# One wait added ahead of an adjacency load in a four-layer graph network kernel

## The diff under test

SyncE waits for one more semaphore before it issues the load of graph 0's plain adjacency. `far` is 1 and `nth(1)` is 2, so it waits until TensorE has finished the transposes of graph 1's top scores. All that SyncE issues after that is behind the new wait too.

```diff
             sync.dma_start(rows_sb[:].rearrange("p a f -> p (a f)"), rows.partition_broadcast(P)).then_inc(s_rows_in, 16)
             sync.wait_ge(s_rows_in, 16)
+            sync.wait_ge(top_ps, nth(far))
             load_adj(0)
             sync.wait_ge(s_adj[0], 16)
             load_adj(1)
```

## What the kernel has to compute

```python
h = jnp.maximum(_layernorm(x, axis=-1), 0.0)
x = x + _L0_gnn_ref(h, adj, ...)        # 4-head attention; edge where adj > 0.5
h = jnp.maximum(_layernorm(x, axis=-1), 0.0)
x = x + _L1_gnn_ref(h, adj, adj, ...)   # max over 7 relations: adj, adj^T, shifts, identity
h = jnp.maximum(_layernorm(x, axis=-1), 0.0)
x = x + _L2_gnn_ref(h, adj, nodemask, ...)  # degree-normalised convolution, relu
h = jnp.maximum(_layernorm(x, axis=-1), 0.0)
x = x + _L3_gnn_ref(h, adj, ...)        # Laplacian layer, softplus
```

## Where the time went without the edit

| what | value |
| --- | --- |
| time, median of 3 | 98.46 us (97.89 to 98.57) |
| time of the profiled execution | 98.37 us |
| its span, slowest core (core 3) | 96.6 us |
| spans of the other cores | 94.8 to 95.7 us |
| busy share of core 3: PE, DVE, POOL, ACT | 89%, 78%, 59%, 51% |
| chain that ended last, core 3: PE, DVE, issue | 73%, 16%, 6% |
| longest "issue" pieces of the chain from 14 to 40 us, core 3 | 1.38 and 1.35 us |
| the same, core 0 | 0.57 and 0.82 us |
| the same, core 5 | 0.82 us |
| first issue of a plain adjacency, cores 0 to 7 | 15.02, 14.29, 15.34, 15.86, 13.62, 16.00, 15.11, 14.14 us |
| instruction fetches of two queues, core 3 | 7 packets, 0.11 MB; 4 packets, 0.03 MB |

### Its profile

How to read it: one execution, slowest core, us unless ns; L and a number is a source line. 1 busy time by engine, 2 the same in 40 slices (tenths; PEclk the granted TensorE clock), 3 DMA queues, 4 the chain that set the end, 5 groups by cost and what they waited for, 6 DMA issues and landing times.

```text
span 96.6 us, 2630 instructions; the slowest of 8 cores (94.8 to 96.6 us)
## 1 busy us (share of the span) xinstructions
PE 86.3 (89%) x956; PEld 67.1 (69%) x956; DVE 75.8 (78%) x262; ACT 49.1 (51%) x126; POOL 57.3 (59%) x104
## 2 busy tenths in 40 slices
PE   1999989894958999999999999999999799999940
PEld 0356757794958999944477754377799699799930
DVE  5587999994997789893799985006999999966881
ACT  3212499999298499976920004330003514436890
POOL 4144380004796504689779986999964904877710
PEclk9999999999999999999999999999999999999999
DMA  2989940850937020000000000000000000000033
GB/s 74 232 203 301 324 152 20 221 221 7 363 98 277 34 88 7 2 2 4 0 3 0 0 3 7 0 0 0 0 0 0 7 0 0 0 0 0 0 109 109
DMA packets 2952, 6.92 MB, mean 72 GB/s; under 512 B 502, under 2 KB 1917, under 8 KB 2429
## 3 DMA queue, kind: packets, MB, share of 16 engines
q1 hardware_dynamic: 2653, 6.51, 22.0%
q10 hardware_dynamic: 288, 0.27, 0.8%
HBM read 6.24 MB, written 0.53 MB: 70 GB/s over the span
## 4 chain that ended last, share of the span: by engine, by line
PE 73%; DVE 16%; issue 6%; ACT 3%; POOL 1%; POOLq 0%; DVEq 0%
PE ps L1311 13%; PE ps L1343 7%; PE ps L1350 7%; PE ps L1423 6%; PE ps L1299 6%; PE ps L1365 5%; PE ps L1229 4%; PE ps L1398 4%; PE ps L1371 4%; PE ps L1374 4%; DVE stat L823 2%; PE ps L1389 2%; PE ps L1281 2%; PE ps L1370 2%; PE ps L1234 2%
## 5 line engine op out<-in xcount | busy, mean ns | idle before, releaser
L643 ACT ACTIVATE side<-ps,sd 128x512 fp8e4<-128x512 f32 x32 | 19.2, 734 | 3.6 <-issue 3.6
L367 POOL TENSOR_TENSOR rstd<-ve,half_neg 128x2 f32<-128x2 f32 x16 | 12.1, 760 | 12.4 <-DVE ve L836 12.2
L975 DVE TENSOR_REDUCE hv<-ps 128x128 f32<-128x896 f32 x8 | 8.6, 1087 | 6.9 <-PE ps L1374 6.9
L1311 PE MATMUL ps<-part_lo,late 128*128 128x66 bf16 x128 | 12.6, 193 | 1.4 <-issue 1.4
L1311 PE MATMUL ps<-val,late 128*128 128x66 bf16 x128 | 12.6, 192 | 1.4 <-issue 1.4
L1311 PEld LDWEIGHTS ps<-part_lo,late 128*128 128x128 fp8e4 x128 | 12.0, 96 | 1.5 <-issue 1.5
L1311 PEld LDWEIGHTS ps<-val,late 128*128 128x128 fp8e4 x128 | 12.0, 97 | 1.5 <-issue 1.5
L1311 PE MATMUL ps<-rest,late 128*128 128x66 bf16 x128 | 12.6, 193 | 0.0
L1311 PEld LDWEIGHTS ps<-rest,late 128*128 128x128 fp8e4 x128 | 12.0, 96 | 0.0
L688 ACT ACTIVATE val<-ps,scales 128x128 f32<-128x128 f32 x8 | 2.5, 366 | 12.7 <-PE ps L1398 12.7
L405 POOL TENSOR_TENSOR rest<-val 128x528 f32<-128x528 f32 x2 | 2.4, 1222 | 9.4 <-DVE val L896 9.4
(11 more groups left out here) (160 smaller groups left out, 257.6 us busy)
## 6 DMA issues: line engine op xcount, KB each, us to landing
adj_tr<-in_adj_t SPq DMA_DIRECT2D x2, 1024.0 KB, 9.5
adj_in<-in_adj SPq DMA_DIRECT2D x2, 1024.0 KB, 5.9
w_sb<-in_w_nodes SPq DMA_DIRECT2D x1, 448.0 KB, 3.6
out_y<-late SPq DMA_DIRECT2D x3, 128.0 KB, 1.7
x_in<-in_x SPq DMA_DIRECT2D x1, 256.0 KB, 3.9
b_sb<-in_b SPq DMA_DIRECT2D x1, 256.0 KB, 3.9
w_norm<-norm_dram SPq DMA_DIRECT2D x1, 256.0 KB, 3.1
last_sb<-in_last_in SPq DMA_DIRECT2D x1, 193.0 KB, 7.9
```

The source lines that it names most:

```text
L367: G.tensor_tensor(rstd[n][g][:, cut], ve[n][g][:, cut], half_neg[:, cut], ALU.pow).then_inc(pow_ok[n], 1)
L643: last = A.activation(side[n % SIDES][:, t, :].rearrange("p (t n) -> p t n", t=T), scores, ACT.Sign, bias=sd[g][:, 0, h, t:t + 1], scale=- ...
L975: V.tensor_reduce(best[g][:, k, :], banks(g, B_REL[k], 2).rearrange("p a n -> p (a n)")[:, F:(RELS + 1) * F] .rearrange("p (r f) -> p f r" ...
L1311: last = mm(bank(g, B_HEADS[g][q][i // 2])[:, o:o + VAL], pos[g][h][:, t, i * P:(i + 1) * P], parts[g][n][:, t, h, :], start=False, stop=( ...
```

## A guess before measuring

TensorE was taken to bound the kernel. The direct effect was 0; the fetch getting ahead meant 97.0 us, falling behind about 99.0 us, and the forecast lay between at 98.2 us, range 96.8 to 99.2.

## Timing with the edit

The edit cost 2.0% of the run time.

The kernel became slower: 100.44 us (median of 4 runs, 99.98 to 101.15) against 98.28 us for the kernel before beside it (median of 4, 97.89 to 98.57), a ratio of 1.020 with a 95% interval of 1.015 to 1.026. The profiled execution took 99.98 us, with a span of 98.2 us on core 4. Before, it was 98.37 and 96.6 us, so the 1.6 us lie inside the span.

What follows compares the result with a forecast made beforehand.

Steps and rivals of the forecast that it cites:

- Directly, the sum is 0.: Plain adjacency loads: going out 0.5 to 3 us later costs 0, since their first reader comes at 35.0 us.
- The gaps are instruction fetches behind the adjacency.: TensorE's two issue gaps on core 3, 1.38 and 1.35 us, were taken for instruction fetches queued behind the 1 MB loads.
- the price of the losing case: If TensorE's fetch still falls behind the load, it lands 0.5 us later and other cores get the gap: about 99.0 us.
- the fetch ahead or behind: TensorE's instruction fetch either gets ahead of the adjacency load, about 97.0 us, or still falls behind it, about 99.0 us.
- the chance of slower, 0.20: Whole kernel: chance 0.20 of becoming slower by over 1%, against 0.45 within 1% and 0.35 faster by over 1%.
- The gain it named: With the fetch ahead, core 3 loses up to 2.7 us of gaps, but the time falls only about 1 to 1.5 us.

Runs made afterwards that it cites:

- the six profiles: Profiles of the kernel before, the change, and four variants of the change: load still later (98.44 us), load earlier (99.98 us), 26 matmuls more (97.88 us), 6 more (99.79 us).

## Review

### Why the prediction was wrong

The main cause of the slowdown: the load of the first plain adjacency, a 1 MB transfer, is now issued 0.1 us after the transposes of the top scores, at 16.8 to 17.3 us instead of 13.6 to 16.0 us. The next block of TensorE's instructions, which it must have after the 86th matmul of the attention heads, then arrives up to 2.5 us late. On core 4 its 16 KB packet ran from 22.37 to 23.31 us, as the last packets of the load ended (22.46 us), and TensorE stood still from 22.23 to 24.71 us. On core 3, which did not stop, the packet ran from 17.97 to 19.58 us. Five of eight cores stopped there for 1.9 to 2.5 us (before: four cores, 0.6 to 1.4 us) and had spans of 97.4 to 98.2 us; the three that did not stop had 95.0 to 95.2 us. The kernel ends with its slowest core. With the wait and the load left alone and TensorE's program made 26 matmuls longer ahead of that point, that stop was gone from all cores and the time was 97.88 us instead of 100.44 us.

- **"Directly, the sum is 0."** The prediction held that nobody reads the plain adjacencies early enough to feel a delay of 0.5 to 3 us. This held. With the load held back by about another 2 us the kernel took 98.44 us, the same as before the change.
- **The gaps are instruction fetches behind the adjacency.** The prediction supposed this of two stops of TensorE without a shown cause, from their closeness to the ends of the loads, and could not see the fetches. The trace has them: before the change, on core 3, the packet of instructions ran from 20.81 to 21.72 us, beside the load's last packets (to 21.68 us), and TensorE resumed at 23.18 us. The runs bear it out: 6 more matmuls ahead moved the first gap from the 86th to the 80th and the second from the 156th to the 150th, and 26 more moved the third from the 230th to the 204th. The Trainium skill, Runtime: NRT & Kernel Launch, section "Instruction fetch mechanics", says that an engine's instructions are refilled in blocks of 16 KiB, 256 instructions, over the sequencer's own DMA queue, while the block ahead is executed. The trace agrees: the gaps are 126 matmuls apart, each of them a weight load and a matmul, so 252 instructions, and 255 or 256 with the waits for semaphores among them on core 4. The profile lists 7 packets and 0.11 MB on the instruction queue, 16 KB each. The same section calls the cost of crossing a block "mostly hidden"; here it was up to 2.9 us on one core, with 6 more matmuls ahead of the attention.
- **The step that failed: the price of the losing case.** The prediction took the slowest core's figures and added half a microsecond: a load issued 0.5 us later, a block 0.5 us later, 99.0 us in all, with 99.2 us as the upper bound. Two of its terms were too small. The load moved further, because core 3 had reached the transposes first of all cores (end at 16.32 us; 16.40 to 17.44 us on the others), while after the change they ended at 16.70 to 17.16 us on the eight. And the gap was not 1.38 us plus a little, but 1.9 to 2.5 us. Part of the arithmetic was there to be done: before the change the gaps of cores 0, 3 and 6 ended 7.3 to 7.8 us after their loads were issued, and 16.9 + 7.3 to 7.8 = 24.2 to 24.7 us against a need at 22.2 us gives 2.0 to 2.5 us. Core 7, with 8.3 us, would have given 3.0 us, so this sum is rough, and its fit is partly chosen.
- **What came on top.** Two cores had a second gap (1.37 and 0.54 us, after the 156th matmul). Two others ran at half the granted clock for a while after the first: core 4 took 4.51 us from the gap's end to the start of the next 96 head matmuls (24.71 to 29.22 us), core 1 took 2.95 us (24.77 to 27.72 us) at full clock. The prediction had neither.
- **Neither all cores nor none.** The prediction weighed two outcomes, the fetch ahead or behind, each for the whole chip, and put its number between them. Both happened at once, on three and on five cores of one execution. With eight cores and the slowest one counted, a race that is lost now and then is a race lost; the chance of slower, 0.20, was far too low for it.
- **The gain it named.** That core 3's 2.7 us would vanish and the time fall only to the other cores' level was right in kind: core 3 went from 96.6 to 95.0 us. It appeared on all cores only when the block was asked for well ahead of the load.

What stays open is what decides a single race. After the change cores 1 and 6 both issued the load at 16.99 us. On core 6 the instruction packet began 0.2 us after the load's first packet, and on core 1 it began 4.0 us after it and TensorE stopped for 2.42 us. Over the 48 cores of the six profiles it began either 0.2 us after the load's first packet at the latest or 3.1 us after it at the earliest, never between. Before the change core 5 issued its load at 16.00 us and had no gap at the 86th matmul because it needed the block later: the packet ended at 21.24 us, and the matmul started at 22.54 us. The request itself is in no row. That it comes near the matmul 126 ahead of the need is worked out from the distance of the gaps; the six packets that followed that matmul most closely began 0.4 to 0.8 us after it, and one began 0.7 us before it.

The Trainium skill, DMA: Bandwidth & Descriptors, section "Queues, rings and completion order", says that each DMA engine alternates between its queues packet by packet, and that such a packet is typically about 9 to 17 descriptors, drained as a whole. The trace agrees with this as far as it goes: it lists the 1 MB load as 128 pieces of 8 KB and 16 of 4 bytes, which is 9 for each of 16 engines if they are spread evenly (an estimate), and the block of instructions on the five cores that stopped began only within 0.5 us of the end of the last piece. It does not show which engine carried the block. Nor is the load all that can hold a block. With the load held back by about 2 us more, four blocks began 2.4 to 3.6 us after the matmul 126 ahead, before any packet of the load, and one of them gave a gap of 1.04 us; in the kernel before, cores 1 and 7 began theirs 1.1 and 1.2 us after the load's last packet had ended. What held these is not shown.

### What to carry to other kernels

When an engine stops with no releaser shown, count its instructions up to the stop, on several cores: a stop that is always at the same instruction, with the next ones a constant count away, is probably its own code arriving late, and the load issued shortly before it was asked for is the suspect. The list of DMA packets by queue settles it: look for the instruction packet that ends just before the engine goes on. A large load that nobody waits for should then be kept away from these requests, either by issuing it well earlier or later or by moving the place in the program with cheap instructions; tying it to a semaphore of the same engine fixes it to one phase on every core, for good or ill. Price such a change by the distribution over all cores, and not from the slowest one.

### What the runs showed of the hardware

A longer program can be faster: cutting 14 filler matmuls into 40 of the same total width took 2.5% off the changed kernel (0.995 against 1.020 times the kernel before).

TensorE's instructions can be followed as 16 KB packets of queue q8. The matmul that needs a block started at least 1.2 us after its packet had ended, on all 48 cores.

A stop can cost a second time through the clock, and not by its length alone. Stretches of 2 us on core 4 after the change (PE busy, PE weight loads busy, DVE, ACT and POOL busy, granted clock, DMA share, GB/s):

```profile
22.00:24.00 2.00, 0.23 (x8) 0.10 (x4) 0.78 (x4) 2.00 (x5) 1.07 (x1) 1.00 0.06 21
24.00:26.00 2.00, 1.29 (x35) 1.29 (x35) 0.77 (x4) 1.09 (x2) 0.00 (x0) 0.88 0.39 98
26.00:28.00 2.00, 2.00 (x28) 1.94 (x26) 1.97 (x6) 0.00 (x0) 1.80 (x2) 0.50 0.99 401
28.00:30.00 2.00, 2.00 (x43) 1.99 (x41) 2.00 (x3) 0.69 (x2) 1.94 (x3) 0.76 0.09 33
```

The same on core 1, which had stopped for nearly as long:

```profile
24.00:26.00 2.00, 1.23 (x36) 1.24 (x37) 0.71 (x3) 1.16 (x2) 0.00 (x0) 1.00 0.92 389
26.00:28.00 2.00, 2.00 (x48) 1.98 (x47) 1.97 (x6) 0.19 (x1) 1.74 (x2) 1.00 0.20 53
```

After its gap of 2.49 us core 4 was granted half the clock, 1.2 instead of 2.4 GHz, from about 25.5 to 29 us, and got 28 matmuls done from 26 to 28 us where core 1 got 48. The drop set in after TensorE was at work again. Core 7 had it after 1.93 us of gap; cores 1, 2 and 5, with 2.42, 2.20 and 1.99 us, did not. Nor did any core of the kernel with 6 more matmuls ahead of the attention, after gaps of up to 2.94 us.
